# A Mamba scan stage on eight cores: dt summed by four identity matmuls, with new orders on the queue and the engines

## The chip, the cores and the metric

One Trainium2 chip, all 8 cores, each with 4 of the 32 images. The metric is the device time in microseconds of the slowest core; before the change it is 1189.8 us, the median of 3 runs (1188.67 to 1189.88).

## What is computed

Four residual layers on x (32 x 32 x 56 x 56, fp32), each x = x + f(groupnorm(x)): a dynamic 3x3 convolution, a Mamba block run on two orders of the channels, a depthwise 5x5 convolution, and a spatial recurrence. The change lies in the second:

```python
u = silu(conv1d(xi) + conv_b)
x_dbl = u @ W_x.T
dt = softplus(x_dbl[..., :dt_rank] @ W_dt.T + b_dt)
Bs, Cs = x_dbl[..., dt_rank:dt_rank + 16], x_dbl[..., dt_rank + 16:]
def step(h, (dt_t, B_t, C_t, u_t)):
    h = exp(dt_t * A) * h + (dt_t * u_t) * B_t
    return h, sum_n(h * C_t)
out = ((ys + u * D_skip) * silu(z)) @ W_out.T
```

64 inner channels, 16 states, 3136 positions, 4 images and 2 channel orders per core.

## The kernel before, in words

`scan_programs` (lines 470 to 1270) writes one instruction stream by hand for each engine, tied by counting semaphores. The work of a core is cut into J = 28 chunks of T = 448 positions, 7 stretches of the sequence times 4 images; a chunk holds 8 units, `UNITS_M`, each a pair of a group of 4 states and one channel order. A unit's tile is 128 partitions by 2 x 448. All streams run `for j in range(J): for u in range(UNITS_M)` and name their global unit `gu = 8j + u`.

In a unit, ScalarE's `decay` (L1038) writes exp(dt A) into PSUM, `times_b` (VectorE L1143, for units 1, 4 and 7 GpSimd L1220) multiplies dt u by B, VectorE's `scan` (L1157) runs the recurrence, GpSimd's `times_c` (L703) multiplies by C, and TensorE's `add_states` (L861) sums the states of two units. `times_b` of unit gu + 1 stands before the scan of gu. B reaches 128 partitions by a matmul, `spread_b` (L847), into one bank, so a spread waits for the reader of the one before; for GpSimd's units ScalarE copies the bank (`copy_b`, L1012).

What a chunk needs is made ahead, between the units. Input products `uz` (L785, L790) of chunk j+3 at u = 6; `silu_exp` (L919) at u = 6; VectorE's denominators (L1116) at u = 7; `silu_log` and `silu_sigmoid` (L926, L933) and VectorE's `silus` (L1109) of chunk j+2 at the next u = 0. Then `dt_proj` (L797), and softplus in pieces: ScalarE's `dt_raw` (L941, L943), exp, rounding, log (L949 to L967), GpSimd's `sp_rest` and `log_full` (L1194, L1201), VectorE's `dt_sum` (L1124):

```python
nc.vector.scalar_tensor_tensor(DD[:, 0, :], XR[:, :], 0.0, LL, ALU.max, ALU.add).then_inc(s_dt, 1)
```

dt_sum of chunk j+1 runs at u = 0 of chunk j, directly before the silus. GpSimd's `dtu` (L1207) forms dt times u. SP stores both to HBM (`store_dd`, L742) and reads them back onto all partitions with four transfers (`spread`, L753, tile DDB, two slots); C goes the same way (`store_c` L723, `spread_c` L735, eight transfers), and `load_xs` (L716) brings the input of chunk j+4. All these transfers stand in SP's one queue, in the order of the program. The first decay and the first times_b of a chunk wait for that chunk's spread.

`bc_proj` (L806, L808) makes B and C of chunk j+1, which ScalarE splits into three bf16 parts (L974 to L994) with TensorE's `minus_upper` and `minus_middle` between; bank 1 holds first the z product for the silus, then these. `Between` puts other layers' work into the chunks: j % 4 = 0 a piece of the input norm, j % 4 = 1 a piece of `Projection` (L1354 to L1390, statistics at u = 7), j % 4 = 2 and 3 shares of the depthwise convolution (L1455) on TensorE. Before the loops a prologue makes chunk 0 and much of chunk 1.

## Time and profile before

| | |
|---|---|
| median of 3 runs | 1189.8 us |
| the profiled execution | 1191.45 us |
| its span, slowest core | 1189.7 us (cores 1180.8 to 1189.7) |
| mean granted TensorE clock | 0.855 |
| busy in the span: TensorE, VectorE, ScalarE, GpSimd | 70%, 72%, 65%, 60% |
| dt store, spreads, C spreads: KB each | 448, 448 (x4 a chunk), 224 (x8 a chunk) |

An engine's busy time counts an instruction from start to end, waiting inside it for a port too. Idle time before an instruction is shown with what released it. Neighbouring VectorE instructions overlap by 0.07 us in the records. The granted clock is a share of 2.4 GHz; 0.50 is 1.2 GHz.

### The profile page before, as it was taken

The numbers are of one execution on the slowest core, as the hardware profiler recorded it, in microseconds if no ns is written. First come the engines' busy times: TensorE is split into PE (matmuls) and PEld (weight loads), VectorE is DVE, ScalarE is ACT, GpSimd is POOL, SyncE is SP. The second block draws the span as 40 slices with busy tenths as digits, with TensorE's granted clock in tenths as the row PEclk, the third lists the DMA queues.
The fourth block names the chain that finished last, engine by engine and source line by source line (L and its number), as shares of the span: only waits on it lengthen the run. The fifth ranks groups of instructions, "written<-read, shape, count | busy, mean of one in ns | idle before, by whom it ended". The sixth has DMA issues, their size and how long they took to land. (4 is left out here: it accounts for less than half of the span.)

```text
span 1189.7 us, 19234 instructions; the slowest of 8 cores (1180.8 to 1189.7 us)
## 1 busy us (share of the span) xinstructions
PE 838.3 (70%) x6726; PEld 354.5 (30%) x6733; DVE 853.6 (72%) x941; ACT 775.6 (65%) x1710; POOL 719.0 (60%) x466
## 2 busy tenths in 40 slices
PE   0998646656557666766766676566467889999995
PEld 0443211211112112211221221122112347776773
DVE  4253159899999999999999999999999562222222
ACT  1256668777776777787678678777765239646176
POOL 5100149999998898899889888988998400000001
PEclk9999758888777788888888888887778989999998
DMA  6800186766876666667666676776666000000001
GB/s 149 168 1 1 49 182 152 170 154 155 186 169 150 161 153 154 155 158 174 156 156 160 152 157 141 166 174 156 155 156 128 19 5 3 3 2 2 2 3 55
DMA packets 45300, 136.60 MB, mean 115 GB/s; under 512 B 12728, under 2 KB 18738, under 8 KB 44946
## 3 DMA queue, kind: packets, MB, share of 16 engines
q1 hardware_dynamic: 45202, 135.36, 50.2%
q8 instruction: 53, 0.87, 0.3%
q14 instruction: 45, 0.37, 0.1%
HBM read 107.81 MB, written 16.11 MB: 104 GB/s over the span
## 5 line engine op out<-in xcount | busy, mean ns | idle before, releaser
L703 POOL TENSOR_TENSOR a_arena<-a_arena 128x896 f32<-128x896 f32 x223 | 433.9, 1958 | 70.5 <-PE k_bank L861 32.9
L1157 DVE TENSOR_TENSOR_SCAN a_arena<-k_pair,a_arena 128x898 f32<-128x898 f32 x224 | 447.3, 2012 | 8.2 <-ACT k_pair L1038 7.8
L1038 ACT ACTIVATE k_pair<-a_arena,a_a_neg 128x448 f32<-128x448 f32 x448 | 264.8, 623 | 95.1 <-DVE a_arena L1157 88.4
L847 PE MATMUL k_bank<-a_B,a_sel 96*128 96x448 bf16 x224 | 95.4, 426 | 232.0 <-DVE a_arena L1143 174.0
L1143 DVE TENSOR_TENSOR a_arena<-k_bank,a_arena 128x896 f32<-128x896 f32 x140 | 150.9, 1078 | 44.4 <-PE k_bank L847 26.0
L1220 POOL TENSOR_TENSOR a_arena<-a_BS,a_arena 128x896 f32<-128x896 f32 x84 | 151.9, 1808 | 15.1 <-ACT a_BS L1012 6.7
L1775 POOL TENSOR_TENSOR d_OUT<-d_OUT,d_X3BC 128x896 f32<-128x896 f32 x3 | 6.3, 2084 | 221.0 <-ACT d_OUT L1909 221.0
L861 PE MATMUL k_bank<-a_arena,k_ksel 128*32 128x448 f32 x896 | 129.2, 658 | 1.6 <-DVE a_arena L703 1.6
L847 PEld LDWEIGHTS k_bank<-a_B,a_sel 96*128 96x128 bf16 x224 | 23.5, 105 | 321.0 <-DVE a_arena L1143 207.6
L1782 PE MATMUL k_bank<-d_warm 128*128 128x448 bf16 (+1 forms) x263 | 91.4, 375 | 0.3 <-issue 0.2
L247 PE MATMUL k_bank<-a_arena 96*128 96x448 f32 x168 | 69.4, 569 | 31.2 <-DMA a_arena<-a_arena 31.2
L1455 PE MATMUL k_bank<-k_X,k_w_d 64*64 64x208 f32 (+7 forms) x414 | 86.6, 386 | 0.0
L312 ACT ACTIVATE k_X<-a_XH 32x112 f32<-32x112 f32 x112 | 45.2, 404 | 57.1 <-DVE a_XH L357 54.5
L1983 DVE TENSOR_TENSOR d_ROWS_T<-k_pair,d_ROWS_T 128x56 f32<-128x56 f32 x109 | 23.6, 217 | 77.2 <-PE k_pair L1833 77.2
L1983 DVE TENSOR_TENSOR d_COLS_T<-k_pair,d_COLS_T 128x56 f32<-128x56 f32 x109 | 23.6, 217 | 76.8 <-PE k_pair L1833 76.8
L1012 ACT ACTIVATE a_BS<-k_bank 128x448 f32<-128x448 f32 x84 | 45.2, 539 | 47.5 <-PE k_bank L847 47.5
L1794 PE MATMUL k_pair<-d_BIASED,d_eye 128*64 128x56 f32 x872 | 63.4, 224 | 1.2 <-ACT d_BIASED L1882 1.2
L1833 PE MATMUL k_pair<-d_COLS_T,d_wr 128*64 128x52 f32 (+1 forms) x1308 | 60.9, 228 | 0.0
L1833 PE MATMUL k_pair<-d_ROWS_T,d_wr 128*64 128x52 f32 (+1 forms) x1308 | 60.9, 228 | 0.0
L797 PE MATMUL k_bank<-a_arena,a_w_dtp 128*128 128x448 f32 x56 | 51.8, 1028 | 6.4 <-DVE a_arena L1109 6.4
L352 DVE TENSOR_TENSOR a_arena<-k_bank,a_arena 128x448 f32<-128x448 f32 x28 | 17.4, 624 | 53.4 <-PE k_bank L247 53.4
L852 PE MATMUL k_bank<-a_arena,a_diag_d 128*128 128x448 f32 x56 | 29.1, 602 | 37.4 <-ACT k_XM L1002 37.4
(195 smaller groups left out, 1466.9 us busy)
## 6 DMA issues: line engine op xcount, KB each, us to landing
a_arena<-dd_scratch SPq DMA_DIRECT2D x112, 448.0 KB, 8.3
a_arena<-c_scratch SPq DMA_DIRECT2D x224, 224.0 KB, 5.9
dd_scratch<-a_arena SPq DMA_DIRECT2D x28, 448.0 KB, 2.5
a_arena<-a_XH SPq DMA_DIRECT2D x112, 56.0 KB, 8.1
a_arena<-a_arena SPq DMA_DIRECT2D x12, 232.0 KB, 12.1
a_arena<-a_arena SPq DMA_DIRECT2D x12, 174.0 KB, 15.1
a_arena<-cw_scratch SPq DMA_DIRECT2D x4, 392.0 KB, 8.0
c_scratch<-a_CR SPq DMA_DIRECT2D x28, 56.0 KB, 7.9
```

Of the source, the lines that this page charges most:

```text
L247: ins = nc.tensor.matmul(CV[u % 3][:, 0:CHW], wconv[:, kw, :], stv[:, i, c * ROWS:(c + 1) * ROWS, kw:kw + W], start=(kw == 0), stop=(kw == 2))
L703: eng.tensor_tensor(HC[:, gu % 4, :, :], HS[:, gu % UNITS_M, :, 1:], CS[:, g % C_SLOTS, gu % HALF_UNITS, :].unsqueeze(1).to_broadcast([P, ...
L847: nc.tensor.matmul(BK[:, 0:T], sel[:, u, :], B3[:, k % 2, :], start=True, stop=True).then_inc(s_bsp, 1)
L861: ins = nc.tensor.matmul(Y[C * q:C * (q + 1), 0:T], ssum[:, :], HC[:, gu % 4, q % DG, :], start=False, stop=(pair % NG == NG - 1))
L1038: ins = nc.scalar.activation(decays(gu, dg), DDB[:, k % 2, br * DG + dg, 0, :], ACT.Exp, scale=a_neg[:, a:a + 1])
L1143: nc.vector.tensor_tensor(DB[:, gu % DB_SLOTS, :, 1:], BK[:, 0:T].unsqueeze(1).to_broadcast([P, DG, T]), DDB[:, k % 2, br * DG:(br + 1) * ...
L1157: nc.vector.tensor_tensor_scan(h, pairs[gu % 2][:, DA_AT:DA_AT + DG * T1], b, 0.0, ALU.mult, ALU.add).then_inc(s_scan, 1)
L1220: nc.gpsimd.tensor_tensor(DB[:, gu % DB_SLOTS, :, 1:], row.unsqueeze(1).to_broadcast([P, DG, T]), DDB[:, k % 2, br * DG:(br + 1) * DG, 1, ...
L1455: ins = nc.tensor.matmul(to[:, :, w0 * B:w1 * B], w_d[src, t, dst], rhs[:, :, (w0 + band) * B:(w1 + band) * B], start=(n == 0), stop=(n == ...
L1782: nc.tensor.matmul(IDLE[:, 0:width], warm[:, 0:P], warm[:, 0:width], start=True, stop=True)
L1794: nc.tensor.matmul(CV[n % 2][m0:m0 + HALF_M, 0:STEP], eye[:, m0:m0 + HALF_M], BIASED[:, p % 2, at:at + STEP], start=True, stop=False)
L1833: ins = nc.tensor.matmul(CV[n % 2][m0:m0 + HALF_M, lo * B:hi * B], w, buf[:, at + (lo + band) * B:at + (hi + band) * B], start=False, stop ...
```

## The change

dt_sum, sp_rest and log_full go. TensorE adds the four parts of softplus by identity matmuls (`softplus_sum`) into bank 1, and ScalarE copies the sum out (`dt_copy`). SP's order within a chunk becomes dt, C, inputs. The spread for chunk 0 is made in two halves. ScalarE's silu log and exp are done by halves. VectorE's denominators read a column of ones in PSUM as second operand. The projection's scaled tile moves to PSUM. TensorE's, ScalarE's and GpSimd's orders within a chunk change. The new semaphores and the removed ones are left out below.

```diff
--- before.py
+++ after.py
@@ -461,8 +461,8 @@
 POOL_UNITS = tuple(POOL_FIRST + POOL_EVERY * i for i in range(POOL_N))
-POOL_AT = {(0, 2): (0, POOL_UNITS[1]), (0, 4): (0, POOL_UNITS[2]), (0, 7): (1, POOL_UNITS[0])}
-SPREAD_AT = {0: ((0, 4), (0, 2)), 1: ((0, 3),), 2: ((0, 7),), 3: ((0, 5),), 4: ((0, 6),), 6: ((1, 0),), 7: ((1, 1),)}
+POOL_AT = {0: (0, POOL_UNITS[0]), 2: (0, POOL_UNITS[1]), 4: (0, POOL_UNITS[2])}
+SPREAD_AT = {0: ((0, 4), (0, 2)), 2: ((0, 7),), 6: ((1, 0),), 7: ((1, 1),)}
@@ -522,18 +522,19 @@
     DD = arena.cut(2, T)
+    LL = DD[:, 0, :]
...
     XR, EE, VV, YG = (TEMPS[:, i, :] for i in range(4))
-    ER, LL = EE, VV
...
     PW = bank[5]
+    ones = bank[1][:, 511:512]
@@ -684,7 +686,14 @@
     def rep_loaded(eng, k):
-        eng.wait_ge(s_rep[k % 2], REP * (k // 2 + 1))
+        if k == 0:
+            eng.wait_ge(s_rep0[0], REP)
+            eng.wait_ge(s_rep0[1], REP)
+        else:
+            eng.wait_ge(s_rep[k % 2], REP * ((k + 1) // 2))
+    def first_half_loaded(eng):
+        eng.wait_ge(s_rep0[0], REP)
...
     def decays(gu, dg):
@@ -749,9 +758,12 @@
             ge(sp, s_dbp, POOL_N * (k - 1))
-            for n in range(NB):
-                sp.dma_start(DDB[DB_ * n:DB_ * (n + 1), k % 2, :, :, :].rearrange("p q a t -> p q (a t)"),
-                             dd_dram[k % 2].rearrange("(q p) a t -> p q (a t)", p=DB_)).then_inc(s_rep[k % 2], 16)
+            for quads in (((0, DG), (DG, QUADS)) if k == 0 else ((0, QUADS),)):
+                for n in range(NB):
+                    lo, hi = quads
+                    sp.dma_start(DDB[DB_ * n:DB_ * (n + 1), k % 2, lo:hi, :, :].rearrange("p q a t -> p q (a t)"),
+                                 dd_dram[k % 2, DB_ * lo:DB_ * hi].rearrange("(q p) a t -> p q (a t)", p=DB_)
+                                 ).then_inc(s_rep0[lo // DG] if k == 0 else s_rep[k % 2], 16)
@@ -760,15 +772,13 @@
         spread_c(0, 1)
-        store_dd(1)
-        spread(1)
         for j in range(J):
-            load_xs(j + 4)
+            store_dd(j + 1)
             store_c(j + 1)
+            spread(j + 1)
...
             spread_c(j + 1, 1)
-            store_dd(j + 2)
-            spread(j + 2)
+            load_xs(j + 4)
...
     def tensor(pe):
@@ -801,6 +811,7 @@
             pe.wait_ge(s_silu, 2 * min(k + 2, J) if k else 2)
+            ge(pe, s_dt, k + 1 if k else 0)
@@ -820,6 +831,20 @@
             nc.tensor.matmul(BCP[LOWER, 0:T], minus_eye[MIDDLE, :], B3[MIDDLE, k % 2, :], start=False, stop=True).then_inc(s_mm, 1)
+        def softplus_sum(k, parts):
+            if k >= J:
+                return
+            to = BCP if k else Y
+            for n in parts:
+                part, ready = ((VV, s_nv), (EE, s_ee), (XR, s_xr), (LL, s_ll))[n]
+                if n == 0 and k:
+                    pe.wait_ge(s_silu, 2 * min(k + 2, J))
+                pe.wait_ge(ready, k + 1)
+                ins = nc.tensor.matmul(to[:, 0:T], eye[:, :], part, start=(n == 0), stop=(n == 3))
+            if n == 3:
+                ins.then_inc(s_sp, 1)
...
         def out_proj(k):
@@ -849,6 +874,8 @@
         def skip_d(j):
...
             ge(pe, s_om, j)
+            if j == 0:
+                pe.wait_ge(s_dt, 1)
@@ -866,6 +893,7 @@
         bc_proj(0)
+        softplus_sum(0, (0, 1, 2, 3))
@@ -877,18 +905,24 @@
             for u in range(UNITS_M):
...
                     spread_b((j + n) * UNITS_M + unit)
+                if u == 0:
+                    if j > 0:
+                        add_states(j * NG - 1)
                 if u == UZ_AT:
...
                 if u == 1:
-                    if j > 0:
-                        add_states(j * NG - 1)
+                    softplus_sum(j + 1, (0, 1))
+                    spread_b(j * UNITS_M + 3)
+                    softplus_sum(j + 1, (2, 3))
...
                 if u == 2:
                     bc_proj(j + 1)
+                    spread_b(j * UNITS_M + 5)
...
                 if u == 3:
                     skip_d(j)
+                    spread_b(j * UNITS_M + 6)
                 if u == 4:
@@ -918,28 +952,27 @@
                 nc.scalar.activation(SE[:, n, :], UZ[n][:, 0:T], ACT.Exp, scale=-1.0, bias=minus_bias[:, n:n + 1]).then_inc(s_se, 1)
...
-        def silu_log(k):
+        def silu_log(k, n):
...
             act.wait_ge(s_q, k + 1)
-            nc.scalar.activation(SE, SE, ACT.Ln).then_inc(s_sl, 1)
-        def silu_sigmoid(k):
-            if k >= J:
-                return
-            act.wait_ge(s_sl, k + 1)
-            nc.scalar.activation(SE, SE, ACT.Exp, scale=-1.0).then_inc(s_sg, 1)
+            nc.scalar.activation(SE[:, n, :], SE[:, n, :], ACT.Ln).then_inc(s_sl, 1)
+        def silu_sigmoid(k, n):
+            if k >= J:
+                return
+            act.wait_ge(s_sl, 2 * k + n + 1)
+            nc.scalar.activation(SE[:, n, :], SE[:, n, :], ACT.Exp, scale=-1.0).then_inc(s_sg, 1)
...
         def dt_raw(k):
...
             act.wait_ge(s_dtp, k + 1)
-            ge(act, s_dt, k)
-            nc.scalar.activation(XR[:, :], DTP[:, 0:T], ACT.Identity, bias=b_dt[:, 0:1]).then_inc(s_xr, 1)
-            ge(act, s_lc, k)
+            ge(act, s_sp, k)
+            nc.scalar.activation(XR[:, :], DTP[:, 0:T], ACT.Relu, bias=b_dt[:, 0:1]).then_inc(s_xr, 1)
@@ -963,8 +996,16 @@
         def sp_log(k):
...
                 return
-            act.wait_ge(s_er, k + 1)
+            act.wait_ge(s_nv, k + 1)
+            ge(act, s_dst, 16 * k)
             nc.scalar.activation(LL, VV, ACT.Ln, scale=-1.0, bias=1.0).then_inc(s_ll, 1)
+        def dt_copy(k):
+            if k >= J:
+                return
+            act.wait_ge(s_sp, k + 1)
+            nc.scalar.activation(DD[:, 0, :], (BCP if k else Y)[:, 0:T], ACT.Copy).then_inc(s_dt, 1)
...
         def c_copy(k):
@@ -1028,7 +1069,9 @@
             ng, br = u // BR, u % BR
-            if u == 0:
+            if gu == 0:
+                first_half_loaded(act)
+            if u == 0 and gu or gu == 1:
@@ -1040,25 +1083,29 @@
         silu_exp(0)
-        silu_log(0)
-        silu_sigmoid(0)
+        silu_log(0, 0)
+        silu_sigmoid(0, 0)
+        silu_log(0, 1)
+        silu_sigmoid(0, 1)
...
         sp_negated(0)
+        sp_log(0)
...
         c_copy(0)
-        sp_log(0)
+        dt_copy(0)
...
         silu_exp(1)
-        silu_log(1)
-        silu_sigmoid(1)
+        silu_log(1, 0)
+        silu_log(1, 1)
+        silu_sigmoid(1, 0)
+        silu_sigmoid(1, 1)
...
         sp_negated(1)
-        sp_log(1)
@@ -1067,33 +1114,36 @@
             for u in range(UNITS_M):
...
                 if u == 0:
+                    silu_log(j + 2, 0)
+                    silu_log(j + 2, 1)
+                    silu_sigmoid(j + 2, 0)
                     copy_b(gu + 4)
-                    silu_log(j + 2)
-                    silu_sigmoid(j + 2)
+                    silu_sigmoid(j + 2, 1)
...
                 decay(gu + 1)
+                if u == 1:
+                    sp_log(j + 1)
                 if u == 2:
+                    dt_copy(j + 1)
                     copy_b(gu + 5)
-                if u == 7:
-                    copy_b(gu + 2)
-                if u == 2:
                     dt_raw(j + 2)
-                    b_upper(j + 1)
...
                 if u == 3:
+                    b_upper(j + 1)
...
                 if u == 4:
-                    sp_rounded(j + 2)
...
                 if u == 5:
                     b_lower(j + 1)
+                    sp_rounded(j + 2)
                 between.scalar(act, j, u)
-                if u == 4:
+                if u == 5:
...
                 if u == 6:
                     silu_exp(j + 3)
-                    sp_log(j + 2)
+                if u == 7:
+                    copy_b(gu + 2)
@@ -1104,8 +1154,8 @@
             ge(v, s_yg, k - Z_SLOTS + 1)
-            v.wait_ge(s_sg, k + 1)
             for n, (to, bias) in enumerate(((U[:, k % U_SLOTS, :], conv_bias[:, 0:1]), (SZ[:, k % Z_SLOTS, :], vcol[:, 1:2]))):
+                v.wait_ge(s_sg, 2 * k + n + 1)
@@ -1113,15 +1163,11 @@
             v.wait_ge(s_se, 2 * k + 2)
-            nc.vector.tensor_scalar(SE, SE, EXP_MAX, 1.0, ALU.min, ALU.add).then_inc(s_q, 1)
-        def dt_sum(k):
-            if k >= J:
-                return
-            v.wait_ge(s_lc, k + 1)
-            ge(v, s_dst, 16 * k)
-            nc.vector.scalar_tensor_tensor(DD[:, 0, :], XR[:, :], 0.0, LL, ALU.max, ALU.add).then_inc(s_dt, 1)
+            if k == 0:
+                nc.vector.memset(ones, 1.0).then_inc(s_one, 1)
+                v.wait_ge(s_one, 1)
+            flat = SE.rearrange("p n t -> p (n t)")
+            nc.vector.scalar_tensor_tensor(flat, flat, EXP_MAX, ones.to_broadcast([P, 2 * T]), ALU.min, ALU.add).then_inc(s_q, 1)
...
         def gate(k):
@@ -1136,7 +1182,9 @@
             k, br = gu // UNITS_M, gu % BR
-            if gu % UNITS_M == 0:
+            if gu == 0:
+                first_half_loaded(v)
+            if gu % UNITS_M == 0 and gu or gu == VECTOR_UNITS[1]:
@@ -1163,10 +1211,8 @@
         silu_denominators(1)
-        dt_sum(0)
...
         silu_denominators(2)
-        dt_sum(1)
@@ -1177,8 +1223,6 @@
                 if u == 0:
-                    if j > 0:
-                        dt_sum(j + 1)
...
                 if u == 7:
@@ -1187,23 +1231,11 @@
     def gpsimd(pool):
-        def sp_rest(k):
-            if k >= J:
-                return
-            pool.wait_ge(s_nv, k + 1)
-            nc.gpsimd.tensor_tensor(ER, VV, EE, ALU.add).then_inc(s_er, 1)
-        def log_full(k):
-            if k >= J:
-                return
-            pool.wait_ge(s_ll, k + 1)
-            pool.wait_ge(s_er, k + 1)
-            nc.gpsimd.tensor_tensor(LL, LL, ER, ALU.add).then_inc(s_lc, 1)
         def dtu(k):
...
             pool.wait_ge(s_dt, k + 1)
+            pool.wait_ge(s_silu, 2 * k + 1)
@@ -1233,29 +1265,18 @@
         nc.gpsimd.memset(CARRY[:, :, :, :], 0.0).then_inc(s_state0, 1)
-        sp_rest(0)
-        log_full(0)
         dtu(0)
-        sp_rest(1)
-        log_full(1)
-        dtu(1)
-        times_b(POOL_FIRST)
...
             for u in range(UNITS_M):
...
                 if u == HALF_UNITS:
                     keep(j, 0)
-                if u == 0:
+                if u == 1:
                     keep(j - 1, 1)
-                if u == 1:
-                    if j > 0:
-                        dtu(j + 1)
-                if u == 5:
-                    sp_rest(j + 2)
-                if u == 7:
-                    log_full(j + 2)
-                if (0, u) in POOL_AT:
-                    ahead, unit = POOL_AT[0, u]
+                if u == 2:
+                    dtu(j + 1)
+                if u in POOL_AT:
+                    ahead, unit = POOL_AT[u]
@@ -1329,8 +1350,9 @@
     def __init__(self, nc, M, bank, temps, fixed, X2, XM, s_om, s_turn):
...
         SQ, RS = (temps[:, i, :] for i in range(2))
-        LV, T1 = RS, SQ
+        LV = RS
         CT, PR, VA = bank[0], bank[0], bank[0]
+        T1 = PR[:, 0:CHW]
@@ -1524,7 +1546,7 @@
             if q == 1 and c >= 1:
-                pe.wait_ge(projection.s_t1, c)
+                pe.wait_ge(projection.s_x2, c)
@@ -1553,7 +1575,6 @@
                 if u == 5:
                     projection.scale(v, c - 1)
-                if u == 6:
...
                 if u == 7:
```

## Rows read from the trace of the kernel before

**Rows 1.** Part 1 of the page: busy time, share of the span, instructions.
```profile
PE 838.3 (70%) x6726; PEld 354.5 (30%) x6733; DVE 853.6 (72%) x941; ACT 775.6 (65%) x1710; POOL 719.0 (60%) x466
```
**Rows 2.** Timeline of VectorE: start, duration, line, operation, tiles, count, idle before.
```profile
188.25 1.08 DVE L1116 TENSOR_SCALAR a_TEMPS<-a_TEMPS 128x896 f32<-128x896 f32 x1
...
884.42 2.00 DVE L1157 TENSOR_TENSOR_SCAN a_arena<-k_pair,a_arena 128x898 f32<-128x898 f32 x1
...
906.75 3.95 DVE L1157 TENSOR_TENSOR_SCAN a_arena<-k_pair,a_arena 128x898 f32<-128x898 f32 x2 [0.23 <-ACT k_pair L1038]
```
**Rows 3.** Timeline of one chunk, from several engines and SP's queue.
```profile
547.37 1.22 DVE L1116 TENSOR_SCALAR a_TEMPS<-a_TEMPS 128x896 f32<-128x896 f32 x1
...
551.56 0.67 DVE L1109 SCALAR_TENSOR_TENSOR a_arena<-k_bank,a_vcol,a_TEMPS 128x448 f32<-128x448 f32 x1
...
553.17 1.13 POOL L1207 TENSOR_TENSOR a_arena<-a_arena 128x448 f32<-128x448 f32 x1
...
554.33 0.34 SPq L742 DMA_DIRECT2D dd_scratch<-a_arena  x1
556.91 1.74 SPq L753 DMA_DIRECT2D a_arena<-dd_scratch  x4
...
558.13 0.63 ACT L941 ACTIVATE a_TEMPS<-k_bank,a_b_dt 128x448 f32<-128x448 f32 x1
558.65 0.64 ACT L943 ACTIVATE a_TEMPS<-k_bank,a_b_dt 128x448 f32<-128x448 f32 x1
...
571.00 1.09 DVE L1143 TENSOR_TENSOR a_arena<-k_bank,a_arena 128x896 f32<-128x896 f32 x1 [0.88 <-issue]
```
**Rows 4.** Instructions of one line: duration ns min/median/max, first and last start.
```profile
L1124 DVE SCALAR_TENSOR_TENSOR a_arena<-a_TEMPS x28: 592/2139/2362, 144.3 to 886.3; 128x448 f32<-128x448 f32 x28
...
L1116 DVE TENSOR_SCALAR a_TEMPS<-a_TEMPS x28: 602/1212/1511, 127.4 to 855.1; 128x896 f32<-128x896 f32 x28
```
**Rows 5.** Timeline: four spreads of dt on SP's queue, and the times_b each released.
```profile
148.69 1.74 SPq L753 DMA_DIRECT2D a_arena<-dd_scratch  x4
...
161.61 1.09 DVE L1143 TENSOR_TENSOR a_arena<-k_bank,a_arena 128x896 f32<-128x896 f32 x1 [5.51 <-DMA a_arena<-dd_scratch]
...
200.73 1.74 SPq L753 DMA_DIRECT2D a_arena<-dd_scratch  x4
...
212.01 1.09 DVE L1143 TENSOR_TENSOR a_arena<-k_bank,a_arena 128x896 f32<-128x896 f32 x1 [1.38 <-DMA a_arena<-dd_scratch]
...
756.09 1.92 SPq L753 DMA_DIRECT2D a_arena<-dd_scratch  x4
...
769.46 1.09 DVE L1143 TENSOR_TENSOR a_arena<-k_bank,a_arena 128x896 f32<-128x896 f32 x1 [0.82 <-DMA a_arena<-dd_scratch]
...
839.94 1.74 SPq L753 DMA_DIRECT2D a_arena<-dd_scratch  x4
...
852.12 1.09 DVE L1143 TENSOR_TENSOR a_arena<-k_bank,a_arena 128x896 f32<-128x896 f32 x1 [0.19 <-DMA a_arena<-dd_scratch]
```
**Rows 6.** Stretches: us, busy of PE, PEld, DVE, ACT, POOL, clock, DMA share, GB/s.
```profile
553.00:557.00 4.00, 3.71 (x11) 0.96 (x12) 4.00 (x5) 1.28 (x3) 3.06 (x3) 0.50 0.51 160
...
841.50:851.00 9.50, 5.44 (x45) 1.90 (x38) 9.26 (x7) 9.33 (x23) 9.06 (x6) 1.00 0.94 196
```
**Rows 7.** Timeline of TensorE at the low clock, then at the high one.
```profile
553.77 1.72 PE L861 MATMUL k_bank<-a_arena,k_ksel 128*32 128x448 f32 x8
555.42 1.86 PE L797 MATMUL k_bank<-a_arena,a_w_dtp 128*128 128x448 f32 x2
557.08 0.58 PE L847 MATMUL k_bank<-a_B,a_sel 96*128 96x448 bf16 x1
...
571.16 1.02 PE L785 MATMUL k_bank<-a_arena,a_w_xi 128*128 128x448 f32 x2 [0.26 <-ACT k_XM L1481]
572.02 0.91 PE L790 MATMUL k_bank<-a_arena,a_w_z 128*128 128x448 f32 x2
```
**Rows 8.** Timeline of VectorE: the first scan.
```profile
162.83 2.03 DVE L1157 TENSOR_TENSOR_SCAN a_arena<-k_pair,a_arena 128x898 f32<-128x898 f32 x1
```

More of the change, by code:

```diff
@@ L645, in scan_programs @@
     s_dbp = M.sem("input_ready_by_gpsimd")
-    s_er = M.sem("softplus_rest")
     s_ll = M.sem("softplus_log")
-    s_lc = M.sem("softplus_log_full")
+    s_sp = M.sem("softplus_summed")
     s_dt = M.sem("dt_ready")
+    s_one = M.sem("one_ready")
     s_dtu = M.sem("dtu_ready")
     s_rep = [M.sem(f"dt_spread{i}") for i in range(2)]
+    s_rep0 = [M.sem(f"first_dt_spread{i}") for i in range(2)]
     s_cst = M.sem("c_stored")
```

## The prediction, made before the changed kernel was run

> **What bounds the kernel now.** The page's first part comes first: VectorE has the most work, yet no engine is busy over the whole span, so the question is what holds each stage [rows 1]. The page's slices show VectorE at nine tenths through the scan stage: 28 chunks of eight units. Every chunk ends with the scan of unit 7, and I call that moment E. E lies at 188.25 for the first chunk and at 884.42 for the 26th, so 25 chunks took 696.2 us, 27.85 us each. The 27th took 24.3 us: its last scan is the first of the two that begin at 906.75, so it ends near 908.7 [rows 2].
>
> Next comes one chunk in order of time [rows 3], from E = 547.37. VectorE runs almost without a gap: denominators, scan 0, dt_sum (L1124), the two silus, and so on. It is dt_sum that the change removes. At its shortest it takes 0.59 us, in the median 2.14 [rows 4]: the operation needs a quarter of what it costs, the rest is waiting inside it. Beside VectorE runs a second chain that a list of waits hardly shows: dt, its product with u on GpSimd (ends 554.30), the store (554.33), four spreads of dt (issued from 556.91), and only then may times_b of the next chunk's unit 0 start. VectorE takes its work in order, and that times_b stands before the scan of unit 7.
>
> How long do the spreads take? Where VectorE waited for them, their end is seen: from first issue to times_b it took 12.9, 11.3, 13.4 and 12.2 us [rows 5]; four of the six such waits stand there. The bytes move at 196 GB/s with the DMA engines 94% busy [rows 6], so nothing but fewer bytes would shorten them. In the shown chunk they land near 556.91 + 12.2 = 569.1, E + 21.7; times_b starts at 571.00, E + 23.6 [rows 3]. The slack is about 1.9 us here, none at the six waits. **VectorE bounds the stage, and the dt transfer stands right behind it.**
>
> **The change, part by part.** VectorE loses dt_sum: some 1.85 us per chunk, between 0.52 and 2.3 (the shortest and longest less the overlap of its neighbours). The denominators go from 1.21 us in the median [rows 4] to that of a two-operand instruction with one PSUM operand and the same 896 columns, 1.09 us as times_b [rows 5]; bounds 0.6 and 1.5, the ends of L1116. The moves of the projection's scale and add (7 of each) I take at nothing: VectorE's waits in those chunks cover them, and uncovered they could give or cost half a microsecond each. Together VectorE asks for 2.05 us less per chunk.
>
> The rows show that waiting, not work, made these two dear. The Trainium skill (SBUF — State Buffer, its part on the shared port pair) says that a VectorE instruction with two SBUF inputs and a GpSimd one that reads SBUF shut each other out for a whole instruction. The trace agrees with 0.59 against 2.14 us; by that rule the removal pays in full, but only while VectorE decides.
>
> GpSimd loses two additions as long as dtu, 1.13 us each [rows 3]. Its times_b of unit 1 moves behind times_c of unit 7: two instructions of under 2 us, done before E + 4, and scan 1 wants it at E + 5.4. Cost zero. ScalarE gets a copy more and splits its two wide silu steps; it has time to spare in a chunk, so only its order counts, below.
>
> **The new dt chain.** dt(j+1) now waits for TensorE, and TensorE waits for silus(j+2), as the sum goes into the bank that they read. From E:
> - Denominators end at 1.1. ScalarE then issues ln, ln, exp, copy_b, exp; two neighbours start 0.52 us apart (558.13, 558.65 [rows 3]), so the last ends near 3.75. The second silu (0.67) ends at 4.4.
> - add_states comes ahead on TensorE, behind a spread_b that waits for copy_b (E + 3.2): 0.5 and 1.65 (553.77 to 555.42) at the low clock [rows 7], until 5.3.
> - Then four fp32 matmuls of 448 columns, with spread_b of unit 3 in their middle. At 1.2 GHz one takes 1.66 us (555.42 to 557.08), at 2.4 GHz 0.86 (571.16 to 572.02) [rows 7]. Which clock? Today this stretch runs low: granted 0.50 from 553 to 557 [rows 6], after TensorE had waited for VectorE. Work resumes at E + 3.25, and since 3.7 us of it weren't enough today, I let the clock rise after 5, at E + 8.5. Two sums low: 8.6. spread_b 0.3, two sums high 1.6, their drain 0.1: **T = 10.6**. Bounds: all high and an early start 8.2; all low 12.5.
> - dt_copy (0.54 and a semaphore), then dtu: T + 1.85, E + 12.45, against 554.30 or E + 6.9 today. GpSimd's times_b of unit 4 stands behind dtu, until E + 14.3; scan 4 wants it near 15.5.
> - Store to first spread 2.55 us, as now (554.33 to 556.91). SP issues the C store ahead of the spreads; its copy is ready by T + 3.5, the dt store lands at T + 4.4, so it holds nothing. The spreads issue at E + 15.0. With C's spreads right behind it took 12.9 us (148.69 to 161.61), with nothing behind 12.2 (839.94 to 852.12) [rows 5]; C is right behind now, but the 12.9 had a second dt store on the queues too: I take 12.6. They land at E + 27.6.
> - C's second spread waits for times_c of unit 3 (about E + 19), the inputs stand behind it; both are out before SP's next store is due, and are wanted a chunk later. Cost zero; if C came late, times_c on GpSimd would slip, which has slack now.
> - times_b 1.0 and scan 7 1.95 end the chunk: E + 30.55. In 6 of the 25 chunks statistics of 1.0 us stand behind scan 7: 30.8 in the mean.
>
> VectorE alone would reach times_b near E + 21 to 23. TensorE reaches spread_b of that unit at E + 25.4 in a depthwise chunk: T, dt_proj 0.9, and the 13.9 us that it takes today from 557.08 to the times_b at 571.00 [rows 3, 7]. Both are earlier than 27.6.
>
> **The sum.** 25 x (30.8 - 27.85) = +73.8. The 27th chunk has no silus: sums from E + 3.7, T = 9.3, chunk 29.2 for 24.3: +4.9. The last has no loop: zero. The start: dt(0) no longer queues on VectorE behind the second denominators, and unit 0 needs only the first half of the spreads; by ScalarE's order the first scan begins near 157 for 162.83 [rows 8]. But dt(1), now made inside chunk 0, needs the loop there: 157.0 + 30.5 = 187.5 for 188.25: -0.8. Sum +78. The profiled execution has 1191.45 us, 1.75 outside its span, and lies 1.65 above the median of 1189.8; on the median this gives **1268 us**. The unknown terms: T (8.2 to 12.5) is worth -62 to +49, the landing (11.3 to 13.4) -34 to +21.
>
> A page would have it otherwise. The Trainium skill (DMA: Bandwidth & Descriptors, Anatomy of one DMA) fits a transfer as 2.0 us plus its bytes at 436 GB/s; for the 1.8 MB of four spreads this is, as an estimate, 6.2 us, and they would be hidden, as in the second rival. Rows 5 and 6 speak against it, with 11.3 us at least.
>
> **Rivals.**
> *The sums run at the high clock:* T = 8.2, chunk 28.4, 25 x 0.55 + 2.5 - 3 = +13: 1203. For it: more matmuls. Against: TensorE now waits for dt as well, so before E + 3.25 it has only small work. Partly high lies between, to 1230. Chance 0.13.
> *Faster: the dt transfer stays hidden.* It stops deciding if the spreads land within 9.7 us of issue (27.85 - 0.24 - 2.95 - 15.0). At half of today's time VectorE decides: 25 x 2.05 + 6 less, 1133. If TensorE bounds the 12 depthwise chunks (25.4 + 2.95 = 28.35, +0.5 each), the other 13 still give 2.05 each: +6 - 27 - 6, 1162. For it: the transfer is hidden in 22 of 28 chunks today. Against: hidden by starting at E + 9.5, not by being short. Chance 0.14.
> *No change:* the terms of the loop fall short by 3 us in total. 0.03.
> *The dt loop decides,* as forecast, 1230 to 1295: 0.70.
>
> A measurement of this kernel can tell about 0.2% from no change. The range reaches down to 1198, just below the high clock's 1203, and up to 1296, a T of 11.7; left out are the faster cases and the upper tail. Faster 0.14, same 0.03, slower 0.83.
>
> **What the profile after would show.** Right: times_b waits for dd_scratch in nearly every chunk, 4 to 6 us; the dt store some 12.5 us after the chunk begins instead of 7; VectorE's busy share in the stage below 80%; the low clock in the first sums. Wrong: no such wait and a gapless VectorE (the loop was misjudged); a store by E + 10 (the clock was high); a landing far from 12.6 us.

## The result and the profile after

The changed kernel takes **1233.3 us** (median of 4 runs, 1233.2 to 1236.3), 1.035 times the time before, with a 95% interval of 1.031 to 1.039. The profiled execution has a span of 1231.5 us on its slowest core (cores 1214.4 to 1231.5), 41.8 more than before. The forecast was 1268 us, in a range of 1198 to 1296: the sign and the mechanism are those of the forecast, the size is a little over half.

Part 1 of the page after, and from part 5 the group of VectorE's times_b (after the bar: busy, mean ns, idle before it, its releaser):

```profile
PE 931.1 (76%) x6957; PEld 403.5 (33%) x6957; DVE 797.3 (65%) x914; ACT 791.7 (64%) x1794; POOL 642.3 (52%) x410
...
L1191 DVE TENSOR_TENSOR a_arena<-k_bank,a_arena 128x896 f32<-128x896 f32 x140 | 151.3, 1081 | 128.7 <-DMA a_arena<-dd_scratch 89.8
```

Against [rows 1], VectorE has 56 us less work and TensorE 93 us more. The work that left VectorE came back as idle time: 89.8 us before times_b, until dt's spreads landed.

VectorE's waits between 188 and 880 us (in all, times, longest):

```profile
DVE a_arena L1191 <- DMA a_arena<-dd_scratch: 79.0, 24, 5.8
DVE a_arena L1191 <- PE k_bank L872: 34.1, 27, 1.8
```

The first line is the wait that was forecast, 24 times. The second one was not: spread_b of unit 3 stands between the second and the third sum, and VectorE's times_b of that unit waits for it. It costs nothing by itself in the 24 chunks where VectorE waits again, for dt, at the end.

One chunk of after, the counterpart of [rows 3]; E is 570.72, and the next E is the last row:

```profile
570.72 1.07 DVE L1170 SCALAR_TENSOR_TENSOR a_TEMPS<-a_TEMPS,k_bank 128x896 f32<-128x896 f32 x1
...
573.81 0.55 PE L872 MATMUL k_bank<-a_B,a_sel 96*128 96x448 bf16 x1 [4.31 <-ACT a_BS L1053]
574.29 1.72 PE L888 MATMUL k_bank<-a_arena,k_ksel 128*32 128x448 f32 x8
575.95 3.36 PE L845 MATMUL k_bank<-a_TEMPS,a_eye 128*128 128x448 f32 x4
579.10 0.56 PE L872 MATMUL k_bank<-a_B,a_sel 96*128 96x448 bf16 x1
579.47 0.94 PE L845 MATMUL k_bank<-a_TEMPS,a_eye 128*128 128x448 f32 x2
...
579.69 1.09 DVE L1191 TENSOR_TENSOR a_arena<-k_bank,a_arena 128x896 f32<-128x896 f32 x1 [1.82 <-PE k_bank L872]
...
580.25 0.91 PE L845 MATMUL k_bank<-a_arena,a_eye 128*128 128x448 f32 x2
...
581.20 0.55 ACT L1008 ACTIVATE a_arena<-k_bank 128x448 f32<-128x448 f32 x1 [2.03 <-PE k_bank L845]
...
581.82 1.14 POOL L1239 TENSOR_TENSOR a_arena<-a_arena 128x448 f32<-128x448 f32 x1 [1.94 <-ACT a_arena L1008]
...
582.99 0.34 SPq L751 DMA_DIRECT2D dd_scratch<-a_arena  x1
584.32 0.31 SPq L732 DMA_DIRECT2D c_scratch<-a_CR  x1
588.18 1.74 SPq L764 DMA_DIRECT2D a_arena<-dd_scratch  x4
...
599.24 1.09 DVE L1191 TENSOR_TENSOR a_arena<-k_bank,a_arena 128x896 f32<-128x896 f32 x1 [5.49 <-DMA a_arena<-dd_scratch]
...
602.19 1.06 DVE L1170 SCALAR_TENSOR_TENSOR a_TEMPS<-a_TEMPS,k_bank 128x896 f32<-128x896 f32 x1
```

It reads as a loop. One of the four sums is two records, so the row of L845 with x4 is the first two of them. TensorE starts the sums at E + 5.2 and ends them at E + 10.4; ScalarE copies, GpSimd multiplies, SP stores (E + 12.3) and spreads (E + 17.5 here, the latest of all; 14.75 in the mean). The spreads land 11.1 us later, after VectorE has stood for 5.5 us. The next E is 2.95 us behind that times_b. VectorE's part in this loop is the denominators at its start (1.07 us), behind which ScalarE's silu steps and copy_b stand, and its last two instructions.

The stretches of the sums and, last, 25 chunks (columns as in [rows 6]):

```profile
573.90:579.10 5.20, 5.20 (x14) 1.54 (x15) 3.97 (x4) 4.44 (x11) 3.12 (x3) 0.50 0.15 32
579.40:581.20 1.80, 1.80 (x6) 1.00 (x6) 1.51 (x2) 0.01 (x1) 0.48 (x1) 0.97 0.00 0
188.00:880.00 692.00, 503.56 (x2362) 172.82 (x2366) 571.91 (x441) 503.85 (x1108) 517.01 (x332) 0.86 0.68 151
```

The first two sums ran at a granted clock of 0.50, that is 1.2 GHz, after TensorE had waited 4.31 us; the last two at 0.97, nearly all 2.4 GHz. In 9 of the 25 chunks the first two took 3.35 us as here; in the others 2.4 to 3.3, since the clock rose within them. The Trainium skill (TensorE: Matmul & The Clock Gate) has the engine start at the lower clock after idling and rise only with sustained work, and this trace agrees.

The last row has VectorE busy for 571.9 of 692 us, 83% of the stage. In the same window of the kernel before it was 649.3 us, 94%.

### The profile page after: what moved, and what is told of

The parts are those of the page before. It is cut to its first block and busy times, and to the rows that moved or that the text cites. A ratio compares the mean times of both kernels' runs of the same rounds, so it can differ in the third digit from the quotient of the medians.

```text
span 1231.5 us, 19750 instructions; the slowest of 8 cores (1214.4 to 1231.5 us)
## 1 busy us (share of the span) xinstructions
PE 931.1 (76%) x6957; PEld 403.5 (33%) x6957; DVE 797.3 (65%) x914; ACT 791.7 (64%) x1794; POOL 642.3 (52%) x410
## 5 line engine op out<-in xcount | busy, mean ns | idle before, releaser
L712 POOL TENSOR_TENSOR a_arena<-a_arena 128x896 f32<-128x896 f32 x223 | 427.1, 1929 | 159.3 <-DVE a_arena L1205 152.6
L1191 DVE TENSOR_TENSOR a_arena<-k_bank,a_arena 128x896 f32<-128x896 f32 x140 | 151.3, 1081 | 128.7 <-DMA a_arena<-dd_scratch 89.8
L1252 POOL TENSOR_TENSOR a_arena<-a_BS,a_arena 128x896 f32<-128x896 f32 x84 | 149.2, 1776 | 19.4 <-ACT a_BS L1053 19.4
L888 PE MATMUL k_bank<-a_arena,k_ksel 128*32 128x448 f32 x896 | 136.1, 690 | 1.6 <-DVE a_arena L712 1.6
L845 PE MATMUL k_bank<-a_TEMPS,a_eye 128*128 128x448 f32 x168 | 114.7, 813 | 2.2 <-ACT a_TEMPS L994 1.6
L1477 PE MATMUL k_bank<-k_X,k_w_d 64*64 64x208 f32 (+7 forms) x414 | 83.8, 377 | 0.0
L845 PEld LDWEIGHTS k_bank<-a_TEMPS,a_eye 128*128 128x128 f32 x168 | 46.1, 295 | 76.9 <-DVE a_arena L1159 36.8
L1239 POOL TENSOR_TENSOR a_arena<-a_arena 128x448 f32<-128x448 f32 x28 | 32.0, 1142 | 62.4 <-ACT a_arena L1008 62.4
L960 ACT ACTIVATE a_TEMPS<-a_TEMPS 128x448 f32<-128x448 f32 x56 | 29.3, 568 | 48.5 <-DVE a_TEMPS L1170 48.5
```

The costliest lines, as they stand in the source:

```text
L712: eng.tensor_tensor(HC[:, gu % 4, :, :], HS[:, gu % UNITS_M, :, 1:], CS[:, g % C_SLOTS, gu % HALF_UNITS, :].unsqueeze(1).to_broadcast([P, ...
L845: ins = nc.tensor.matmul(to[:, 0:T], eye[:, :], part, start=(n == 0), stop=(n == 3))
L888: ins = nc.tensor.matmul(Y[C * q:C * (q + 1), 0:T], ssum[:, :], HC[:, gu % 4, q % DG, :], start=False, stop=(pair % NG == NG - 1))
L1191: nc.vector.tensor_tensor(DB[:, gu % DB_SLOTS, :, 1:], BK[:, 0:T].unsqueeze(1).to_broadcast([P, DG, T]), DDB[:, k % 2, br * DG:(br + 1) * ...
L1252: nc.gpsimd.tensor_tensor(DB[:, gu % DB_SLOTS, :, 1:], row.unsqueeze(1).to_broadcast([P, DG, T]), DDB[:, k % 2, br * DG:(br + 1) * DG, 1, ...
L1477: ins = nc.tensor.matmul(to[:, :, w0 * B:w1 * B], w_d[src, t, dst], rhs[:, :, (w0 + band) * B:(w1 + band) * B], start=(n == 0), stop=(n == ...
```

## The experiments

All times are medians, set against runs of the kernel before on the same chip: 1192.6 us for experiments 1, 3, 4 and 5, 1192.9 for 2, 6, 7 and 8, and 1190.5 for 9 to 11. "dt wait" is VectorE's wait for the spreads, per chunk; landing is from first issue to the times_b that waited.

**1. One matmul instead of four (a_one_matmul).** Of softplus only the main part of the logarithm reaches dt; the other three parts are left out.

```diff
-                ins = nc.tensor.matmul(to[:, 0:T], eye[:, :], part, start=(n == 0), stop=(n == 3))
+                if n == 3:
+                    ins = nc.tensor.matmul(to[:, 0:T], eye[:, :], part, start=True, stop=True)
```

> The changed kernel with one identity matmul instead of four (the log part alone, so dt is not the whole softplus). Theory (the dt loop decides): the sum ends near E + 7.8 instead of 10.05, the dt store and the landing come 2.2 us earlier, the wait of times_b for dt shrinks from 3.2 to about 1 us, and 25 chunks give 25 x 2.2 = 55 us: about 1178. Rival (TensorE is simply overfull and its own work decides, not the transfer): the time falls by the work, 3 x 0.8 us x 28 = 67 us, and the dt wait stays as it is. Rival (VectorE decides): no change.

Measured: 1194.3 us, ratio 1.001 (1.000 to 1.003). The sum ends at E + 8.4, landing 11.5, chunk 27.85 us. VectorE's waits:

```profile
DVE a_arena L1192 <- DMA a_arena<-dd_scratch: 65.0, 25, 5.9
...
DVE a_arena L1192 <- PE k_bank L873: 10.1, 25, 1.4
```

Three sums fewer return all that the change had cost, but the dt wait is still there in every chunk. The four matmuls are the price; the place in the loop is what makes it payable. It gave less than expected, as the sum could not end before 8.4: that matmul, still at the low clock, waits for ScalarE's logarithm. And the dt wait went from 3.2 us a chunk to 2.6, not to 1: VectorE's waits for spread_b shrank too, from 34.1 to 10.1 us in all, so it stood at times_b sooner.

**2. Two matmuls more (a_two_more),** the result unchanged.

```diff
             for n in parts:
...
+                for _ in range(2 if n == 0 and k else 0):
+                    nc.tensor.matmul(to[:, 0:T], eye[:, :], part, start=True, stop=True)
                 ins = nc.tensor.matmul(to[:, 0:T], eye[:, :], part, start=(n == 0), stop=(n == 3))
```

> The changed kernel with two more identity matmuls ahead of the four (same result). Theory (the dt loop decides): they stand in the loop; the sum starts in the same place at the low clock, so it ends 1.6 to 3.3 us later (part of the longer run falls to the high clock), T from 10.05 to 12 to 13, the wait of times_b for dt grows by as much less what spread_b of unit 3 already holds VectorE up, and 25 chunks give +50 to +75 us: about 1295. Rival (the transfer is bound by bytes and queueing, not by its start): less than 15 us more.

Measured: 1279.0 us, ratio 1.071 (1.067 to 1.076). The sum ends at 11.45, landing 11.6, chunk 30.9. Of the 3.3 us that two sums cost at the low clock only 1.4 reached T, since more of what follows ran at the high one. The dt wait did not grow (80.3 us in all, for 79.0); it is the wait for spread_b behind the sums that did, from 34.1 to 63.3. The loop sets the chunk, and VectorE's idle time is split between two names.

The three versions, and the fourth experiment, fall on one line:

| | T | landing | chunk | chunk less T and landing |
|---|---|---|---|---|
| one matmul | 8.37 | 11.48 | 27.85 | 8.00 |
| four (after) | 10.05 | 11.31 | 29.25 | 7.89 |
| four, inputs ahead of C | 10.00 | 11.34 | 29.22 | 7.88 |
| six | 11.45 | 11.61 | 30.90 | 7.84 |

**3. Half of the spread (a_half_spread).** From the third chunk on, the four transfers carry the first half of their rows of dt and dt u; the rest of the tile keeps older values.

```diff
-            for quads in (((0, DG), (DG, QUADS)) if k == 0 else ((0, QUADS),)):
+            for quads in (((0, DG), (DG, QUADS)) if k == 0 else ((0, QUADS if k == 1 else DG),)):
```

> The changed kernel with the spreads of dt from chunk 2 on carrying only the first half of the rows (units of the second channel order use older dt). Theory (the dt loop decides): landing goes from 11.3 us to about 6.8, more than the wait of 3.2 us, so the wait vanishes and another bound of 26 to 26.7 us a chunk shows: 1150 to 1170. Rival (TensorE's four matmuls decide): nothing changes, 1233.

Measured: 1174.2 us, ratio 0.984 (0.981 to 0.986). The dt wait is gone, and this is what stands in its place:

```profile
DVE a_arena L1191 <- PE k_bank L872: 56.6, 45, 2.8
DVE a_arena L1205 <- ACT k_pair L1081: 16.0, 27, 0.7
```

So with a hidden transfer the change is a gain of 18 us, a third of what VectorE's lost work would be worth (25 x 2.05 + 6), and a little less than the expectation had. Over chunks 10 to 24 the lengths repeat as 28.2, 28.3, 27.3 and 25.5 us. Two of four come out at the 28.35 that the second rival gave to a chunk bound by TensorE; of the other two only one falls below its 25.8.

**4. Inputs ahead of C (a_inputs_second).**

```diff
             spread(j + 1)
+            load_xs(j + 4)
             spread_c(j + 1, 0)
             spread_c(j + 1, 1)
-            load_xs(j + 4)
```

> The changed kernel with the inputs' four loads directly behind the dt spreads, as they stood before, and C behind them. Theory on the landing (11.3 us now, 12.5 before): the inputs' short packets mix into the dt spreads; then landing grows to about 12.3 and the time by 25 x 1.0 = 25 us: 1258. Rival (a queue's transfers run in order, what is behind dt doesn't touch it): landing stays 11.3, time within 5 us of 1233.

Measured: 1233.8 us, ratio 1.036 (1.033 to 1.039), landing 11.34. Whether C or the inputs stand directly behind the dt spreads makes no difference. With nothing behind them, in experiment 5, they took 10.95 us in the mean, so by these rows what follows is worth some 0.4 us. The theory that the inputs there would cost 25 us falls.

**5. The old queue order (a_queue_old)** with the new place of the sum.

```diff
         for j in range(J):
+            load_xs(j + 4)
+            store_c(j + 1)
+            spread_c(j + 1, 0)
+            spread_c(j + 1, 1)
             store_dd(j + 1)
-            store_c(j + 1)
             spread(j + 1)
-            spread_c(j + 1, 0)
-            spread_c(j + 1, 1)
-            load_xs(j + 4)
```

> The changed kernel with the queue order of before (inputs, C, dt). Theory: the dt store then stands behind the second spread of C, which waits for the fourth times_c (about E + 19), so dt is issued after E + 23 and lands after E + 36: chunks of some 39 us, +250 us: about 1480. Rival (the queue order is worth little): within 10 us of 1233.

Measured: 1661.6 us, ratio 1.393 (1.390 to 1.397). SP's queue; E is 527.33:

```profile
547.59 2.37 SPq L725 DMA_DIRECT2D a_arena<-a_XH  x4
550.00 0.56 SPq L732 DMA_DIRECT2D c_scratch<-a_CR  x1
551.85 3.55 SPq L744 DMA_DIRECT2D a_arena<-c_scratch  x8
555.45 0.42 SPq L751 DMA_DIRECT2D dd_scratch<-a_arena  x1
564.00 1.73 SPq L764 DMA_DIRECT2D a_arena<-dd_scratch  x4
```

The load of the inputs stood at the head until E + 20.3, with the finished dt behind it. The expectation fell 180 us short, mainly by one term: the dt store itself, issued at E + 23.0 in the mean as expected, stood behind C's eight spreads, and the dt spreads went out 8.1 us after it (8.55 in these rows) where 2.5 were allowed. The new queue order is no gain by itself; it is what the new place of the sum needs.

**6. The sum a chunk earlier (c_early):** the change with the sums of chunk j+2 between the halves of `uz` in chunk j, dt u at the next u = 0, and the queue in the order C, inputs, dt.

```diff
             ins.then_inc(s_uz, 1)
+            if k > 2:
+                softplus_sum(k - 1, (0, 1, 2, 3))
+                pe.wait_ge(s_dt, k)
             nc.tensor.matmul(UZ[1]
...
-                    softplus_sum(j + 1, (0, 1))
                     spread_b(j * UNITS_M + 3)
-                    softplus_sum(j + 1, (2, 3))
...
                 if u == 6:
-                    silu_exp(j + 3)
+                    silu_exp(j + 3, (0,))
+                    dt_copy(j + 2)
+                    silu_exp(j + 3, (1,))
...
-                if u == 2:
+                if u == 0 and j > 0:
                     dtu(j + 1)
```

> The changed kernel with the same four matmuls, made a chunk earlier: the sum of chunk j+2 between the two halves of uz in chunk j (bank 1 is free there), dtu at the start of the next chunk, the dt store behind the inputs on the queue as before. Theory (only the place of the sum costs): the store goes out near E + 4, dt lands near E + 18, no wait for it; TensorE's work then bounds the depthwise chunks near 27.5 us and VectorE the others near 26: 1150 to 1185. Rival (the four matmuls cost wherever they stand): 1215 or more.

Measured: 1196.8 us, ratio 1.003 (1.000 to 1.007). The store goes out at E + 1.1, VectorE never waits for dt, and the time is still that of before. Rows around the E at 558.81, from TensorE, ScalarE and VectorE:

```profile
555.53 0.91 PE L853 MATMUL k_bank<-a_arena,a_eye 128*128 128x448 f32 x2
...
556.48 0.55 ACT L1015 ACTIVATE a_arena<-k_bank 128x448 f32<-128x448 f32 x1 [1.08 <-PE k_bank L853]
...
557.08 1.02 PE L806 MATMUL k_bank<-a_arena,a_w_z 128*128 128x448 f32 x2 [0.64 <-ACT a_arena L1015]
...
558.14 0.64 ACT L960 ACTIVATE a_TEMPS<-k_bank,a_minus_bias 128x448 f32<-128x448 f32 x1 [1.11 <-PE k_bank L806]
...
558.81 1.09 DVE L1179 SCALAR_TENSOR_TENSOR a_TEMPS<-a_TEMPS,k_bank 128x896 f32<-128x896 f32 x1 [0.86 <-ACT a_TEMPS L960]
```

Sum, copy, second half of `uz`, second exponential, denominators: a chain through a shared bank again, now at the chunk's end. VectorE waited for it between 188 and 880 us: 44.9 us on this core, 41.1 to 44.6 on cores 5 to 7. The result lies between the two forecasts: the place in the dt loop was worth some 37 us, and here too the sums take what VectorE saves.

**7. The other way: the kernel before, with dt_sum given to GpSimd (b_pool_sum).** ScalarE's copy of the projection becomes a Relu, and GpSimd adds. Nothing of the change's TensorE part is in it, nor in experiments 8 to 11.

```diff
-DTP[:, 0:T], ACT.Identity, bias=b_dt[:, 0:1]).then_inc(s_xr, 1)
+DTP[:, 0:T], ACT.Relu, bias=b_dt[:, 0:1]).then_inc(s_xr, 1)
...
-            nc.vector.scalar_tensor_tensor(DD[:, 0, :], XR[:, :], 0.0, LL, ALU.max, ALU.add).then_inc(s_dt, 1)
+            nc.gpsimd.tensor_tensor(DD[:, 0, :], XR[:, :], LL, ALU.add).then_inc(s_dt, 1)
```

> The kernel before, with dt_sum moved from VectorE to GpSimd (ScalarE's Identity becomes Relu, GpSimd adds the two). Queue, TensorE and orders stay. Theory (the removal of dt_sum from VectorE is worth its full 1.85 us a chunk when the dt chain is left early): VectorE asks for 26.0 us; GpSimd grows to about 25.9 us of work, so some is lost: 1150 to 1165. Rival (the saving can't be had, the wait inside dt_sum turns up in another instruction or as a GpSimd delay): 1185 or more.

Measured: 1188.6 us, ratio 0.995 (0.991 to 0.998): 4 us saved, of the 48.9 that dt_sum takes in 26 chunks before. Two groups of VectorE between 188 and 900 us, the denominators and the projection's add:

```profile
L1116 DVE TENSOR_SCALAR a_TEMPS<-a_TEMPS 128x896 f32<-128x896 f32 x24 | 37.0, 1541 | 0.9 <-ACT a_TEMPS L919 0.9
...
L1387 DVE SCALAR_TENSOR_TENSOR k_X<-k_norm_temps,k_bias_p,k_X 128x448 f32<-128x448 f32 x6 | 13.2, 2201 | 0.0
```

Before, their means were 1227 and 979 ns. Waiting inside an instruction is not saved with the instruction: part of it went over to the next ones of the same kind (7.5 and 7.3 us), another part became waits for the silus (14.2) and for dt (19.2 for 3.2).

**8. The same, and those too without a second SBUF input (b_pool_sum_all):** denominators against a column of ones in PSUM, the projection's scaled tile in PSUM, the silu steps by halves, as in the change.

```diff
+            flat = SE.rearrange("p n t -> p (n t)")
-            nc.vector.tensor_scalar(SE, SE, EXP_MAX, 1.0, ALU.min, ALU.add).then_inc(s_q, 1)
+            nc.vector.scalar_tensor_tensor(flat, flat, EXP_MAX, ones.to_broadcast([P, 2 * T]), ALU.min, ALU.add).then_inc(s_q, 1)
...
-        LV, T1 = RS, SQ
+        LV = RS
+        T1 = PR[:, 0:CHW]
```

> The same, with three parts of the change taken over: the denominators with the ones column in PSUM, the silu steps by halves, the projection's scaled tile in PSUM. Theory: another 0.2 us a chunk on VectorE, and GpSimd is shut out less: 5 to 10 us below the kernel with dt_sum on GpSimd alone, 1145 to 1158. Rival (these parts cost, since the denominators lose their short form of 0.6 us and ScalarE issues two instructions more): 5 us or more above it.

Measured: 1172.3 us, ratio 0.981 (0.974 to 0.987). The two groups are down to 1.06 and 0.68 us. The gain is there, but the time is far above the 1145 to 1158 expected, and VectorE's dt wait was 25.2 us between 188 and 880 us.

**9. The denominators alone (b_denominators),** the first three lines of that diff, on the kernel before.

> The kernel before with one part of the change: the denominators read the ones column in PSUM. Theory (as priced: 1.07 us instead of a median of 1.21, and GpSimd isn't shut out by it): 0.15 to 0.3 us a chunk on the bounding engine, 4 to 8 us: 1184 to 1189 where before is 1192. Rival (its short form of 0.6 us is lost and nothing is gained, or dt_sum waits for GpSimd by as much more): no change or up to 5 us more.

Measured: 1180.4 us, ratio 0.992 (0.989 to 0.994), ten us for an instruction that became 0.16 us shorter. Where they come from is seen one instruction later. First the kernel before, VectorE and GpSimd, from the E at 715.84:

```profile
715.84 1.49 DVE L1116 TENSOR_SCALAR a_TEMPS<-a_TEMPS 128x896 f32<-128x896 f32 x1
...
717.41 1.77 POOL L1220 TENSOR_TENSOR a_arena<-a_BS,a_arena 128x896 f32<-128x896 f32 x1 [0.56 <-issue]
719.14 1.93 POOL L703 TENSOR_TENSOR a_arena<-a_arena 128x896 f32<-128x896 f32 x1
...
719.19 2.36 DVE L1124 SCALAR_TENSOR_TENSOR a_arena<-a_TEMPS 128x448 f32<-128x448 f32 x1
```

Then b_denominators, core 7, from the E at 706.75:

```profile
706.75 1.06 DVE L1122 SCALAR_TENSOR_TENSOR a_TEMPS<-a_TEMPS,k_bank 128x896 f32<-128x896 f32 x1
...
708.32 1.78 POOL L1226 TENSOR_TENSOR a_arena<-a_BS,a_arena 128x896 f32<-128x896 f32 x1 [0.56 <-issue]
709.71 0.88 DVE L1130 SCALAR_TENSOR_TENSOR a_arena<-a_TEMPS 128x448 f32<-128x448 f32 x1
...
710.05 2.31 POOL L705 TENSOR_TENSOR a_arena<-a_arena 128x896 f32<-128x896 f32 x1
```

Before, dt_sum begins 0.05 us after GpSimd's times_c and takes 2.36 us; with shorter denominators it begins 0.34 us ahead of it and takes 0.88, and it is times_c that is long (2.31 for 1.93). In both, times_c begins at E + 3.30. Core 7 of the kernel before has the first picture too, with 2.37 us for dt_sum. Even the 0.88 has a wait in it, it seems: GpSimd's times_b runs until 710.10, and the shortest dt_sum takes 0.59 us [rows 4]. Core 7 against core 7: dt_sum's mean falls from 1.77 to 1.16 us in 26 chunks (-15.9 us), the denominators give 3.9, and 5.3 come back as a wait for the silus.

**10. Denominators, silu halves and projection tile (b_three_parts),** experiment 8 without the move to GpSimd.

```diff
-            nc.scalar.activation(SE, SE, ACT.Ln).then_inc(s_sl, 1)
+            nc.scalar.activation(SE[:, n, :], SE[:, n, :], ACT.Ln).then_inc(s_sl, 1)
```

> The kernel before with three parts of the change (denominators, silu by halves, the projection's scaled tile in PSUM); the dt chain and dt_sum on VectorE stay. Theory: 5 to 12 us less, 1180 to 1187; what the kernel with dt_sum on GpSimd and all three gives beyond this (1172) is then the worth of taking dt_sum off VectorE. Rival (dt_sum takes back what they give, since it then meets GpSimd at another moment): within 3 us of before.

Measured: 1181.5 us, ratio 0.993 (0.990 to 0.995): nothing on top of the denominators. So the change's small parts are worth 0.7 to 0.8% on the kernel before, and the denominators alone give as much.

**11. Experiment 8 with the sum a chunk ahead (d_pool_early):** GpSimd adds dt of chunk j+2 at u = 7, behind log_full, and forms dt u at the next u = 0.

```diff
                 if u == 0:
                     if j > 0:
-                        dt_sum(j + 1)
-                    keep(j - 1, 1)
+                        dtu(j + 1)
                 if u == 1:
-                    if j > 0:
-                        dtu(j + 1)
+                    keep(j - 1, 1)
...
                     log_full(j + 2)
+                    dt_sum(j + 2)
```

> dt_sum on GpSimd and the three parts, and dt_sum moved up to u = 7, directly behind log_full, dtu to the next u = 0. Theory (what is left to lose in that kernel is the dt wait of 1.0 us a chunk): the store goes out near E + 5.5 instead of 8.7, the wait for dt vanishes, 10 to 25 us below 1172: 1148 to 1162. Rival (GpSimd, 92% busy, now bounds; order doesn't matter): 1168 to 1176.

Measured: **1159.4 us**, ratio 0.973 (0.970 to 0.976), faster than both kernels. Part 1 of its page, and GpSimd's steps with the spreads they lead to:

```profile
PE 863.5 (75%) x6733; PEld 359.2 (31%) x6733; DVE 802.5 (69%) x914; ACT 776.1 (67%) x1766; POOL 732.6 (63%) x494
...
553.99 1.14 POOL L1210 TENSOR_TENSOR a_arena<-a_TEMPS 128x448 f32<-128x448 f32 x1
...
558.70 1.14 POOL L1217 TENSOR_TENSOR a_arena<-a_arena 128x448 f32<-128x448 f32 x1
...
562.39 1.73 SPq L755 DMA_DIRECT2D a_arena<-dd_scratch  x4
```

VectorE's busy time is that of after (797.3), but without four matmuls and a copy in the dt loop. The spreads go out at E + 10.0 in the mean, for 14.75 after the change, and the dt wait is 12.3 us between 188 and 880 us; it was expected to vanish, with a store at E + 5.5, where the mean is 6.5. Against experiment 10, with the same three parts and dt_sum on VectorE (ratio 0.993), the gain is clear of noise, 2%. Against experiment 8 it is not: 0.973 (0.970 to 0.976) for 0.981 (0.974 to 0.987) overlap. That the earlier place helps rests on the dt wait, 12.3 us for 25.2.

## Why the prediction was right, and where it was off

Means of the 25 chunks, from E:

| term of the sum | forecast | measured |
|---|---|---|
| sums start | 5.3 | 5.2 |
| T, the sum's end | 10.6 | 10.05 (9.3 to 10.9) |
| dt u ends | 12.45 | 11.85 |
| spreads issued | 15.0 | 14.75 |
| landing | 12.6 | 11.3 (10.8 to 12.8) |
| times_b of the next unit 0 | 27.6 | 26.05 |
| chunk | 30.8 | 29.25 |
| dt wait | 4 to 6 | 3.2 |

VectorE at the four moments that frame the sum: the first scan, the first E, E of the 26th chunk (its second row here), and the two scans that end the 27th chunk and begin the last:

```profile
160.25 2.03 DVE L1205 TENSOR_TENSOR_SCAN a_arena<-k_pair,a_arena 128x898 f32<-128x898 f32 x1
...
190.13 1.06 DVE L1170 SCALAR_TENSOR_TENSOR a_TEMPS<-a_TEMPS,k_bank 128x896 f32<-128x896 f32 x1
...
920.33 1.12 DVE L1412 BATCH_NORM_STATS2 k_bst<-k_X 128x6 f32<-128x112 f32 x4
921.37 2.01 DVE L1205 TENSOR_TENSOR_SCAN a_arena<-k_pair,a_arena 128x898 f32<-128x898 f32 x1
...
946.97 3.94 DVE L1205 TENSOR_TENSOR_SCAN a_arena<-k_pair,a_arena 128x898 f32<-128x898 f32 x2
```

By marks as in [rows 2]: the start +1.9 (190.13 for 188.25), 25 chunks of 731.24 us for 696.17, +35.1; the 27th ends near 948.9, 27.5 us long for 24.3, +3.2; the rest +1.6. That is the 41.8 of the span. Forecast: -0.8, +73.8, +4.9 and zero.

- **That the dt loop becomes the bound: shown.** Experiments 1, 2 and 4 move chunk and loop together, with 7.8 to 8.0 us left over each time; half the bytes end the wait.
- **That VectorE's saving is worth nothing then: shown** by its waits for dt before times_b in 24 chunks, and by experiment 3, where 18 us of the saving appear once the transfer is hidden. But its busy share in the stage was 83%, where the forecast had below 80%, and the dt wait 3.2 us, where it had 4 to 6: both go with a chunk of 29.25 us instead of 30.8.
- **The landing: the term that was mis-sized,** 12.6 for 11.3. It makes 1.3 of the 1.55 us per chunk, over 32 of the 36 us between forecast and span. The four waits of [rows 5] were a fair sample: the trace has a landing for each transfer, and on the same core the last of the four landed 12.3 us after the first issue in the mean of all 28 chunks (10.6 to 13.3). What failed is the step from there: that this time would carry over, since "nothing but fewer bytes would shorten them". With the same bytes it became 1 us shorter. The list of DMA issues (count, KB each, median us from issue to landing) has it for before, core 4; before, core 0; after, core 2:

```profile
a_arena<-dd_scratch SPq DMA_DIRECT2D x112, 448.0 KB, 8.3
...
a_arena<-dd_scratch SPq DMA_DIRECT2D x112, 448.0 KB, 7.6
...
a_arena<-dd_scratch SPq DMA_DIRECT2D x108, 448.0 KB, 7.3
```

  Core 4 was the slowest core before, and the rows of the prediction are its rows. There, and on cores 3 and 7, the spreads took 12.1 to 12.3 us over the 25 chunks; on the other five cores of the same execution 11.0 to 11.3; after the change 11.1 to 11.4 on all eight. The difference is made before the first of the four transfers lands: 5.8 us on core 4 before, 4.4 on core 2 after. The other three follow within 6.5 and 6.8 us. So the steady rate is not the reason. Part of the difference is a late start: on core 4 before, the first packet moves 1.7 us after the issue in the mean of 25 chunks, although no earlier transfer of its queue was under way; on core 0 of the same execution it is 0.9 us, and on core 2 of the kernel after 0.8. Why three cores of the kernel before are late stays open.

  Waits alone can mislead, though by less: in experiments 10 and 11, where six or seven chunks waited, those took 11.9 and 12.0 us, and all chunks 11.4 and 11.5. The fit that the prediction took from the Trainium skill (DMA: Bandwidth & Descriptors, Anatomy of one DMA), 2.0 us plus the bytes at 436 GB/s, is one of transfers that GpSimd issues, while these are SP's; the estimate of 6.2 us made with it is far below every landing here.
- **T:** 0.55 early. I let the clock rise at E + 8.5, from one row of before; in 16 of 25 chunks it rose within the first two sums, which then ended by E + 8.5. T went down to 9.3 there, and was 10.4 to 10.9 in those that ran both low.
- **From store to spread:** 2.87 for 2.55 us, the other way. SP's queue shows what it waited for, the landing of dt's store, and not C's store between:

```profile
SPq L764 <- DMA dd_scratch<-a_arena: 25.4, 24, 3.4
```

  Before, the mean had been 2.6 us (2.5 to 3.5), so the row was a fair one; the longest after, 5.2, is in the shown chunk. Why some stores land later is open.
- **The start:** +1.9 for -0.8. The first scan began at 160.25, not 157.0; from there the first chunk took 29.9 us, for 30.5 forecast. A small term, and read from an order instead of from rows.
- **The hidden-transfer rival** did not come; experiment 3 shows its mechanism sound, and 1162 some 10 us too fast. **The rival of the high clock** did not come: the first sums ran at 0.50.
- **The denominators** were priced at 0.12 us a chunk. On the kernel before they are worth 10 us; in the change this lies under the dt wait.

## What to carry to other kernels

Before moving work off the busiest engine, follow the value it makes to the next chunk's first use: a step in a loop through HBM costs its full length there, and saves nothing on the engine that now waits. In this kernel such a step paid a chunk ahead, on the engine that makes its last input (experiment 11), and not on a fast one that has to wait for a shared bank (the change, and experiment 6). And take a transfer's time from its landings, on several cores, not from one core's waits: here three of eight cores were 1 us slower than the rest, and the page shows the slowest.
